# A planned transformer block: the plan charges a change of matmul shape, 64-row low products of two neighbouring blocks stand side by side, and the set-up becomes steps of the plan

**Profile.** The page is one execution under the profiler, slowest core; times in us unless marked ns, Lnnn a source line. Parts: engine busy times, 40 slices in busy tenths (PEclk is TensorE's granted clock), DMA queues, the critical chain, the costliest instruction groups (busy, mean ns, idle before and its releaser), DMA issues.

```text
span 414.3 us, 14249 instructions; the slowest of 8 cores (408.2 to 414.3 us)
## 1 busy us (share of the span) xinstructions
PE 388.7 (94%) x5572; PEld 264.1 (64%) x5572; DVE 282.2 (68%) x797; ACT 269.0 (65%) x564; POOL 275.9 (67%) x346
## 2 busy tenths in 40 slices
PE   7794968969899999999999999999999999999996
PEld 3663644847657766686668666766686757666553
DVE  5462577897766898579857984888289927845601
ACT  1521513635697778876888588857976796687490
POOL 7349059445559956996589849974884299557491
PEclk9668859997999999999999999999999999999999
DMA  7960100002000211021101020003000300010001
GB/s 196 293 221 2 58 3 3 5 1 60 2 2 5 60 67 52 5 61 59 62 2 59 18 106 2 5 2 118 2 3 4 119 2 3 3 60 2 23 36 60
DMA packets 5681, 19.08 MB, mean 46 GB/s; under 512 B 766, under 2 KB 2174, under 8 KB 5616
## 3 DMA queue, kind: packets, MB, share of 16 engines
q1 hardware_dynamic: 4544, 13.85, 9.9%
q10 hardware_dynamic: 1072, 4.32, 3.4%
HBM read 13.35 MB, written 4.82 MB: 44 GB/s over the span
## 4 chain that ended last, share of the span: by engine, by line
PE 79%; POOL 5%; DVE 4%; DMA 4%; issue 3%; SPq 2%; ACT 1%; DVEq 0%; ACTq 0%; POOLq 0%
PE ps L590 27%; PE ps L808 17%; PE ps L586 6%; PE ps L752 5%; PE ps L699 5%; DMA xs<-in_x_win 4%; PE ps L598 4%; PE ps L639 4%; PE ps L734 4%; PE ps L489 3%; POOL h_lo L1346 2%; PE ps L628 1%; POOL xs L1338 1%; POOL xtok L1317 1%; PE ps L629 1%
## 5 line engine op out<-in xcount | busy, mean ns | idle before, releaser
L1346 POOL TENSOR_TENSOR h_lo<-gelu,h_hi 128x392 f16<-128x392 f32 x96 | 88.9, 929 | 24.7 <-ACT h_hi L961 23.0
L1362 POOL TENSOR_TENSOR probs<-expd,row_inv 128x392 f32<-128x392 f32 x48 | 39.3, 844 | 40.8 <-DVE row_inv L1224 40.8
L961 ACT ACTIVATE gelu<-ps,bias 128x392 f32<-128x392 f32 x96 | 59.9, 624 | 5.0 <-PE ps L590 4.8
L1338 POOL TENSOR_TENSOR xs<-xs,vec 128x784 f32<-128x784 f32 (+1 forms) x32 | 36.6, 1167 | 37.5 <-DMA xs<-in_x_win 37.5
L961 ACT ACTIVATE h_hi<-ps,bias 128x392 f16<-128x392 f32 x96 | 60.5, 630 | 0.0
L808 PE MATMUL ps<-h_hi,w_hi 128*128 128x392 f16 (+1 forms) x192 | 48.2, 335 | 0.3 <-POOL h_lo L1346 0.3
L808 PE MATMUL ps<-h_hi,w_lo 128*128 128x392 f16 (+1 forms) x192 | 47.5, 329 | 0.0
L808 PE MATMUL ps<-h_lo,w_hi 128*128 128x392 f16 (+1 forms) x192 | 47.5, 329 | 0.0
L1353 POOL TENSOR_TENSOR logits<-logits,row_max 128x392 f32<-128x392 f32 x48 | 39.5, 843 | 7.0 <-DVE row_max L1211 6.8
L1072 DVE BATCH_NORM_STATS2 stats<-ps 98x6 f32<-98x192 f32 x64 | 18.7, 352 | 34.2 <-PE ps L629 34.1
L1287 POOL TENSOR_TENSOR rstd<-var,power_sb 98x4 f32<-98x4 f32 (+1 forms) x25 | 29.8, 1191 | 12.4 <-DVE less L1083 12.4
(11 more groups left out here) (148 smaller groups left out, 1054.4 us busy)
## 6 DMA issues: line engine op xcount, KB each, us to landing
xs<-in_x_win SPq DMA_DIRECT2D x8, 588.0 KB, 3.9
out_dram<-xs SPq DMA_DIRECT2D x7, 588.0 KB, 2.8
xtok<-in_x_tok ACTq DMA_DIRECT2D x6, 588.0 KB
score_bias<-in_mask SPq DMA_DIRECT2D x6, 196.0 KB, 12.6
xtok<-in_x_tok SPq DMA_DIRECT2D x1, 588.0 KB
out_dram<-xs SPq DMA_DIRECT2D x3, 196.0 KB, 1.9
stage<-in_w_fc SPq DMA_DIRECT2D x1, 576.0 KB, 16.7
stage_a<-in_w_a SPq DMA_DIRECT2D x1, 480.0 KB, 10.3
```

Source lines behind the costliest of these rows:

```text
L961: act.activation(tile, bank("f", i, m)[:, 0:T], ACT.Gelu, bias=bias[:, BF1 + j:BF1 + j + 1], scale=1.0 / W_SCALE).then_inc(done, 1)
L1338: return pool.tensor_tensor(x1, x1, vec[:, col:col + 1].unsqueeze(2).to_broadcast(list(x1.shape)), ALU.add)
L1346: pool.tensor_tensor(h_lo[par][:, j, :], gelu[:, i % HT, :], h_hi[par][:, j, :], ALU.subtract).then_inc(low_done, 1)
L1362: pool.tensor_tensor(probs[:, par, p].rearrange("p g b n -> p (g b) n")[:, :, 0:N], expd[:, n % PH, :].rearrange("p (w n) -> p w n", n=N), ...
```

**Timings so far.**

| what | before |
|---|---|
| median time | 415.99 us |
| profiled execution, time / span | 416.07 / 414.3 us |
| spans of the eight cores | 408.2 to 414.3 us |
| granted TensorE clock, mean of a core | 0.954 to 0.971 |
| PE busy | 388.7 us (94%), 5572 matmuls |
| DVE, ACT, POOL busy | 282.2, 269.0, 275.9 us (68%, 65%, 67%) |
| chain that ended last | PE 79%, POOL 5%, DVE 4%, DMA 4%, issue 3% |

**Task.**

```python
xn = layernorm(x over channels) * norm1_g + norm1_b        # eps 1e-5
xw = windows(roll(xn, (-3, -3)))                           # (16*64, 49, 192)
q, k, v = xw @ qkv_w.T + qkv_b                             # 6 heads of 32
attn = softmax(q * 32**-0.5 @ k.T + rpb + mask)
out = (attn @ v) @ proj_w.T + proj_b
x = x + roll(unwindow(out), (3, 3))
h = gelu((layernorm(x) * norm2_g + norm2_b) @ fc1_w.T + fc1_b)   # erf gelu
x = x + h @ fc2_w.T + fc2_b
```

**Modification.** Four things are changed. The weights-still product of a 128-column block can take its low product of the last 64 channels with 64 rows for each image, in two different halves of the rows, where `both_images` took all 128 rows twice; it does so where two such blocks (queries or keys, the first of the projection, hidden) are neighbours in TensorE's list, at the end of the first and the start of the second. The plan knows four shapes of matmul, adds 100 ns before a step on TensorE of another shape than the last, and adds 1492 ns to the key by which such a step is chosen. Six entries of `AFTER` are dropped, and ranks, spare banks and arrival times are other numbers. The set-up (bias sums on TensorE, weight halves on ScalarE and VectorE, score tables on GpSimd) becomes steps with needs of their own, each in two or more pieces; the mask is loaded once per kind and not three times.

```diff
-WARM_UPS = (26, 8)
+WARM_UPS = (28, 8)
...
+SHAPE_CHANGE, STAY = 100, 1492
...
+    "qkv_biases": ("pe", 2, 2700, -504765), "qkv_biases_out": ("dve", 1, 370, -3294636),
+    "qkv_weights_hi": ("act", 4, 600, -2506077), "qkv_weights_lo": ("dve", 4, 660, -2022382),
+    "sum_tables": ("pool", 1, 3500, -1228456), "sum_late_tables": ("pool", 1, 3500, 891534),
...
-SPARE = {"qk": 3, "ql": 1, "v": 3, "s": 2, "pt": 1, "o": 2, "pj": 2, "yt": 3, "ny": 3, "f": 3}
+SPARE = {"v": 2, "s": 2, "pt": 3, "o": 2, "yt": 1, "f": 3, "r": 3, "bf": 3}
...
+def shape(step, i):
+
+    if step == "scores":
+        return "rows"
+    if step == "attend":
+        return "columns"
+    narrow = step == "queries_keys_45" or (step, i) == ("project", 1)
+    return "narrow" if narrow or (step == "contract" and i >= 2 * HT) else "full"
+
+
+BROAD = ("queries_keys", "project", "hidden")
+
+
+def meetings(sequence):
+
+    low_at, waiting = {}, None
+    for step, i, s in sequence:
+        if step not in BROAD or (step, i) == ("project", 1):
+            waiting = None
+        elif waiting:
+            low_at[waiting], low_at[step, i, s], waiting = "end", "start", None
+        else:
+            waiting = (step, i, s)
+    return low_at
...
-            key = (at + LOOKAHEAD * rank, rank)
+            stays = engine != "pe" or shape(step, i) == last_shape
+            if not stays:
+                at = max(at, free[engine] + SHAPE_CHANGE)
+            key = (at + LOOKAHEAD * rank + (0 if stays else STAY), rank)
...
+            def met(dst, a_hi, a_lo, three, cols, low_at):
+
+
+                def low(start, stop):
+                    return [nc.tensor.matmul(dst[par], wb_lo[side(par), cols], three[par][side(par)],
+                                             start=start, stop=stop) for par in range(2)]
+
+                firsts = low(True, False) if low_at == "start" else None
+                lasts = []
+                for par in range(2):
+                    for n, (w, a) in enumerate(((wa_hi, a_hi), (wa_lo, a_hi), (wa_hi, a_lo),
+                                                (wb_hi, three))):
+                        last = nc.tensor.matmul(dst[par], w[:, cols], a[par],
+                                                start=firsts is None and n == 0,
+                                                stop=firsts is not None and n == 3)
+                    lasts.append(last)
+                return low(False, True) if firsts is None else lasts
...
-            for p in range(PH):
-                sp.dma_start(score_bias[:, 0, p, :], mask[:, 0]).then_inc(bias_table_in, 16)
-            load_tokens(sp, 1)
+            sp.dma_start(score_bias[:, 0, 0, :], mask[:, 0]).then_inc(bias_table_in, 16)
...
-                    pe.wait_ge(vec_in, 16)
-                    pe.wait_ge(qkv_in, 32)
-                    biases(bank(*BIAS_TILE)[:, T:], OQ, BF1, BETA1)
-                    pe.wait_ge(qkv_ready, 1)
```

More of the change, by code:

```diff
@@ new lines @@
+    "statistics_1": ("dve", 4, 520, 512088), "deviation_1": ("dve", 1, 900, -4539943),
+    "inverse_1": ("pool", 1, 1300, 795118),
+    "normalise_1": ("pool", 4, 970, -2055699),
+    "to_channels_1": ("pe", 3, 340, -325840),
+    "normed_hi_1": ("act", 3, 380, -1213763), "normed_lo_1": ("dve", 3, 480, 225055),
+    "queries_keys": ("pe", 2, 1660, -4224321), "queries_keys_45": ("pe", 2, 930, -205804),
+    "queries_keys_hi": ("act", 4, 470, -3244200), "queries_keys_lo": ("dve", 4, 540, 188982),
@@ new lines @@
+    "queries_keys_45_hi": ("act", 2, 470, 190351), "queries_keys_45_lo": ("dve", 2, 540, 457153),
+    "values": ("pe", 2, 1640, -298816), "values_act": ("act", 2, 380, -2840886),
+    "values_dve": ("dve", 2, 460, 240744),
+    "scores": ("pe", 6, 640, -594558), "biased": ("dve", 6, 480, 11913),
+    "row_maxima": ("dve", 6, 480, 186179), "subtract_max": ("pool", 6, 800, 13310),
+    "exponent": ("act", 6, 420, 196088), "row_sums": ("dve", 6, 480, 165013),
+    "inverse_sums": ("dve", 6, 120, 117625), "normalise": ("pool", 6, 800, -3113869),
@@ new lines @@
+    "turn_probs": ("pe", 8, 290, -24274), "probs_first": ("act", 8, 420, -979704),
+    "probs_second": ("dve", 8, 480, -1329505),
+    "attend": ("pe", 8, 500, -1383748), "attended_hi": ("act", 2, 940, -80675),
+    "attended_lo": ("dve", 2, 1080, 1191467),
+    "project": ("pe", 2, 1700, -4580442), "shortcut": ("pool", 2, 1200, -265550),
+    "projected": ("dve", 3, 480, 959700),
[4 rows of a table added]
+    "hidden": ("pe", HT, 1660, -594706), "activate": ("act", 12, 942, 739605),
+    "hidden_lo": ("pool", 12, 890, -3372105), "add_fc2_bias": ("pool", 2, 1200, -3784613),
@@ L95 @@
+    "proj_weights_hi": ("act", 1, 550, -1271874), "proj_weights_lo": ("dve", 1, 600, -1282190),
+    "fc2_weights_hi": ("act", 2, 670, 284191), "fc2_weights_lo": ("dve", 2, 740, 1123656),
+}
+ONCE = ("qkv_biases", "qkv_biases_out", "qkv_weights_hi", "qkv_weights_lo", "sum_tables",
+        "sum_late_tables", "fc1_biases", "fc1_biases_out", "fc1_weights_hi", "fc1_weights_lo",
+        "proj_weights_hi", "proj_weights_lo", "fc2_weights_hi", "fc2_weights_lo")
 LENGTHS = {("normed_hi_1", 0): 760, ("normed_lo_1", 0): 960, ("normed_hi_2", 0): 760,
@@ L103 @@
[L103 to L107, removed]
+ARRIVAL = {("statistics_1", 0): 5300, ("statistics_1", 1): 13500, ("shortcut", 0): 21000,
+           ("shortcut", 1): 26000, ("shortcut", 2): 28500, ("qkv_biases", 0): 9900,
+           ("qkv_weights_hi", 0): 9900, ("sum_tables", 0): 14500, ("fc1_biases", 0): 18500,
+           ("fc1_weights_hi", 0): 18500, ("proj_weights_hi", 0): 18500,
+           ("fc2_weights_hi", 0): 23500, ("sum_late_tables", 0): 25000}
@@ L136 @@
     "biased": lambda s, i: [("scores", i // 2 * 2 + 1, s),
-                            ("exponent", (i - PH) % (2 * PH), s - (i < PH))],
+                            ("exponent", (i - PH) % (2 * PH), s - (i < PH))]
+                           + [("sum_tables", 0, 0)] * (s == 0)
+                           + [("sum_late_tables", 0, 0)] * (s == PLAIN),
     "row_maxima": lambda s, i: [("biased", i, s)],
@@ new lines @@
+    "qkv_biases_out": lambda s, i: [("qkv_biases", 1, 0)],
+    "qkv_weights_hi": lambda s, i: [("deviation_1", 0, 0)],
+    "qkv_weights_lo": lambda s, i: [("qkv_weights_hi", i, 0)],
+    "sum_tables": lambda s, i: [], "sum_late_tables": lambda s, i: [],
+    "fc1_biases": lambda s, i: [], "fc1_biases_out": lambda s, i: [("fc1_biases", 0, 0)],
+    "fc1_weights_hi": lambda s, i: [("deviation_1", 0, 0)],
+    "fc1_weights_lo": lambda s, i: [("fc1_weights_hi", i, 0)],
+    "proj_weights_hi": lambda s, i: [], "proj_weights_lo": lambda s, i: [("proj_weights_hi", 0, 0)],
@@ L184 @@
          "scores": "s", "turn_probs": "pt", "attend": "o", "project": "pj", "to_tokens_2": "yt",
-         "to_channels_2": "ny", "hidden": "f", "contract": "r"}
+         "to_channels_2": "ny", "hidden": "f", "contract": "r", "qkv_biases": "bq",
+         "fc1_biases": "bf"}
 READS = {"normed_lo_1": lambda i: [("nt", i)],
@@ L222, in opened @@
         return [(tile, i // HT)] if i % HT == 0 else []
+    if step == "qkv_biases":
+        return [(tile, 0)] if i == 0 else []
     return [(tile, i)] if tile else []
+def shape(step, i):
[16 more added lines that the diff above has]
+    return low_at
 def plan():
@@ L243, in plan @@
         for step in STEPS:
-            for i in range(STEPS[step][1]):
+            for i in range(0 if s and step in ONCE else STEPS[step][1]):
                 waiting.setdefault((engine_of(step, i, s), step), []).append((step, i, s))
@@ L247, in plan @@
     bank, before, unread, warm = {}, {}, {}, {}
+    last_shape = "full"
     table, loads, left = None, dict.fromkeys(TABLES.values(), 0), sum(map(len, waiting.values()))
@@ L287, in plan @@
         waiting[engine, step].pop(0)
+        if engine == "pe":
+            last_shape = shape(step, i)
         tiles_of = opened(step, i)
-        if tiles_of and (step, s) != ("to_channels_1", 0):
+        if tiles_of and (step, s) not in (("to_channels_1", 0), ("qkv_biases", 0)):
             ready_at = sorted(t for t in bank_free if t is not None)[len(tiles_of) - 1] + HANDOVER
@@ L470, in emptied @@
                 return [(hh_done, 2 * HT, i + 1)]
+            if kind in ("bq", "bf"):
+                return [((qkv_bias_ready, fc1_bias_ready)[kind == "bf"], 0, 1)]
             return [(f2_sum, 3, i + 1)]
         order, BANK, BEFORE, _, _, WARM = plan()
-        BIAS_TILE = next(tile for tile in BANK
-                         if BEFORE[tile] is None and (tile[0], tile[2]) not in (("nt", 0), ("qk", 0)))
         def bank(kind, i, s):
@@ L513, in side, with qkv_part, fc2_part @@
             return slice(CB * par, CB * par + CB)
+        def qkv_part(i):
+            return slice(OQ, OV) if i < 2 else slice(OV, OF1)
+        def fc2_part(i):
+            return slice(HT * C // 2 * i, HT * C // 2 * (i + 1))
         block = ctx.enter_context(nc.Block())
@@ L557, in _ @@
```

(156 more changed lines are left out.)

122 lines of the change are left out of this document (57 added, 65 removed), and 8 rows, old and new, of the table STEPS.

**After the run.** Slower: a run takes 4.0% more time than it did.

The changed kernel takes 433.17 us (median of 4 runs, 431.54 to 434.34) against 416.0 us: ratio 1.0396, 95% interval 1.0361 to 1.0432. It is slower by 17 us.

The account below looks back on a forecast made before the run. The prediction took TensorE to bound the kernel from about 100 to 400 us. Its terms gave 416.0 - 4.5 - 5.3 - 2 = 404 us, set at 405 for the cost of longer stays, range 397 to 414 us.

Parts of the forecast that it names:

- TensorE bounds the kernel from 100 to 400 us: Between 200 and 250 us TensorE is busy all 50 us, other engines 39 to 40, so its savings shorten the time.
- A meeting saves 0.15 us: Where two blocks meet, four low products become two slots: 0.33 us less about 0.19 for shape changes; 30 meetings, 4.5 us.
- Staying in a shape saves 0.095 us for each change that goes: In TensorE's list, seven of 21 shape changes a pair go; over eight pairs, 56 x 0.095 = 5.3 us saved.
- The set-up brings 2 us: Before the first pair, weight and table work no longer stands as a lump and less is loaded: 2 us saved.
- Longer stays cost some of it back: Longer stays in a shape delay the next pair's softmax chain, moving the forecast from 404 to 405 us.
- The way to the other side: Staying starves the engines feeding TensorE, 1.5 us a pair, and the clock falls longer: +12, +2, -10, 420 us; slower: 0.13.
- Its second half: In the set-up, the new order lets the clock fall for longer: +2 us of the way to 420 us.

**Why the prediction was wrong.**

The main cause of the loss is the new lists. With all of the changed code but the old lists of the four engines and banks the kernel took 414.51 us, 18.7 less than the changed kernel; by the ratios to the kernel before, each timed beside it, 0.9919 against 1.0396, or 4.8%. The new lists make TensorE wait: it is idle for 23.3 us after 100 us, 2.3 before. Most of these waits are for VectorE, ScalarE and GpSimd (16 of 22 us on the slowest core): with half the columns in their steps from the third pair on the changed kernel lost 15.0 us of its 433.17, the kernel before 2.4 of its 416.75.

Point by point:

- *TensorE bounds the kernel from 100 to 400 us, so what is taken from it there ends in the time.* This step failed first. TensorE had hardly a gap, but the softmax chain ran on the same beat of 42.9 us from pair to pair: in the kernel before GpSimd ends its last normalising step just as the transposes of probabilities are due. The side by side products alone saved 0.36 us a pair in the hidden blocks, and the time stayed (416.08 against 415.44 us): the transposes then waited for GpSimd, the last contraction waited 1.3 us for it in place of 0.3, and TensorE stopped in the scores for 0.5 to 1.1 us; with VectorE, ScalarE and GpSimd at half their columns the same products brought the beat from 42.89 to 42.53 us and the time from 414.39 to 412.23. "50.00 busy of 50" could not tell of this second limit, and not of short waits either, because a matmul is recorded for 0.33 us and its slot is 0.166.
- *A meeting saves 0.15 us, 30 meetings make 4.5 us.* The mechanism was right, the size a little off: 0.13 us by the trace, and 24 meetings, or 3.1 us of TensorE's work. With the products alone in the kernel before, and the other engines at their whole work, none of it reached the time. The Trainium skill, page "TensorEngine Tiling (Array Packing)", section "Tiling Modes", says that a switch of mode drains TensorE and that tiles work independently; this trace has a delay that fits the first, 0.26 us from start to start into the 64-row shape in place of 0.17, and agrees with the second, four products in two slots.
- *Staying in a shape saves 0.095 us for each change that goes.* More went than I said, 81 and not 56 (161 to 80), worth 7.7 us by the same price. But it was priced as if the order were free. In the kernel before, putting the score halves together took 30 changes away and made it 0.6% slower: the beat stayed at 42.9 us, and idle time of TensorE grew by 3 us.
- *The set-up brings 2 us.* It was under-sized. With the old lists, the whole changed code stands at 0.9919 of the kernel before and the side by side products alone at 1.0022; the difference, about 1.0% or 4 us, is the set-up's, and the first pair stands 4 us earlier (83.0 us, before 87.1).
- *Longer stays cost some of it back* was set at 1 us without a working, and this is the term that turned the sign. The new lists cost 18.7 us against the old ones under the same code. The way to the other side that the prediction named at 420 us, staying that starves the engines that feed TensorE so that each pair loses 1.5 us, is in kind what happened, with TensorE waiting for those engines, and it was larger: 433 us. Its second half, a set-up in which the clock falls for longer, did not: up to 100 us the granted clock is 0.85 on the slowest core, 0.81 before. The clock fell later, to 0.88 from 100 to 150 us and 0.93 from 200 to 250, where it had been 1.00.

What stays open: which of the numbers behind the lists does it (the 1492 ns for staying, the ranks, the spare banks). The experiments change the lists as a whole. Without the 1492 ns the new plan makes a list with 150 changes of shape, so this number does gather the shapes, but no list that differs in it alone was timed. The dropped entries of `AFTER` (five, by the two kernels) have no part in it: the plan makes the same lists with them put back. What is left in the changed kernel when the other engines do half their columns, 3.8 us over the kernel before treated alike (418.17 against 414.39; 1.4% by the ratios), goes with waits on issue in the scores (5.6 us on the slowest core) and with idle time of TensorE that is still 15.4 us, against 1.5; what causes it was not tested.

**What to carry to other kernels.**

A list in which an engine waits for nothing can be held by two loops of the same length: before a saving on that engine is counted, look at what releases it where the loops meet, and check that this other chain has slack there. Fewer switches are bought with order: work that stands between a product and its use can hide the evictions, and pulling like work together can take that cover away (here 81 switches fewer came with 21 us more idle time of TensorE), so price a new order by the waits that it opens and not by the switches that it drops alone. Before reading a longer time between two marks as a loss, count the work that the list puts between them. When a change carries a re-tuned plan and new code, run the new code on the old plan; here that alone separated a gain of 0.8% by the code from a loss of 4.8% by the lists.

**What the runs showed of the hardware.**

In long runs of the small score matmuls TensorE at times stops with nothing to wait for but issue. The timeline of PE in the changed kernel:

```profile
219.54 0.21 PE L813 MATMUL ps<-k_lo,q_full 32*49 32x49 f16 x3
221.86 0.23 PE L813 MATMUL ps<-k_lo,q_full 32*49 32x49 f16 x1 [2.11 <-issue]
...
222.99 0.66 PE L739 MATMUL ps<-ident_sb,xs 128*98 128x128 f32 x2
```

The records of the instruction queue (46 blocks of 16 KB) have a block that landed at 220.6 us, 1.3 us before the stop ends. The stops that end at 138.77 and 335.56 us in this trace, and one at 269.56 us in the kernel before, also end 1.4 to 1.5 us after a block has landed. This fits a list that is used up faster than it is fetched, but no run took the fetch away. The Trainium skill, page "Runtime: NRT & Kernel Launch", section "Instruction fetch mechanics", says that instructions are refilled in blocks of 16 KiB and that the cost of crossing from one to the next is mostly hidden; the size agrees with the records, and here, where a score matmul with its weight load takes some 10 ns, a stop of 2.1 us stands in the open.

A stop costs more than itself. The stretches around it:

```profile
215.00:220.00 5.00, 4.68 (x219) 3.09 (x216) 3.24 (x7) 3.11 (x6) 2.25 (x3) 1.00 0.03 8
220.00:225.00 5.00, 3.14 (x99) 3.00 (x100) 4.45 (x12) 1.59 (x3) 3.41 (x5) 0.58 0.02 3
225.00:230.00 5.00, 5.00 (x41) 4.46 (x40) 3.33 (x10) 1.68 (x4) 3.21 (x4) 0.74 0.00 0
```

From 215 to 220 us the granted clock was 1.00 (2.4 GHz); over the next ten, with the stop in them, it is 0.58 and 0.74, so for most of that time it stood at the lower level of 1.2 GHz. The pair of transposes at 222.99 us is recorded for 0.66 us; the same pair takes 0.38 us in the kernel before at full clock.
